# Third attention layer of a graph network on Trainium2: bfloat16 tables in three parts, locations spread by TensorE, more rows gathered in the sum

## The chip, the cores and the metric

The kernel is one program on one core of a Trainium2 chip. The metric is device time in microseconds (us), the median of the timed runs. Engine names are those of the profile: PE is TensorE (PEld its weight loads), DVE VectorE, ACT ScalarE, POOL GpSimd, SP the engine that issues most of the DMAs.

## The reference, cut to what matters

Four graph layers alternate with four feed-forward layers over 3125 nodes of width 256 and 50000 edges sorted by destination. Only the third graph layer is touched. It has 4 heads; its attention is a softmax over the edges of each destination and one self-loop per node:

```python
def _L2_gnn_ref(x, edge_index, W, att_src, att_dst, bias):
    h = (x @ W).reshape(N, HEADS, HEAD_DIM)
    a_src = jnp.einsum('nhd,hd->nh', h, att_src)
    a_dst = jnp.einsum('nhd,hd->nh', h, att_dst)
    e = jax.nn.leaky_relu(a_src[src] + a_dst[dst], 0.2)
    m = jax.ops.segment_max(e, dst, num_segments=N)
    e = jnp.exp(e - m[dst])
    denom = jax.ops.segment_sum(e, dst, num_segments=N)
    out = jax.ops.segment_sum((e / denom[dst])[:, :, None] * h[src], dst, num_segments=N)
    return out.reshape(N, HEADS * HEAD_DIM) + bias
```

## The kernel before

Nodes stand in NT = 25 tiles of 128 partitions. Edges are sorted into STEPS = 416 steps of 128, each step within one destination tile, and four steps make a group, so every loop below runs over SG = 104 groups (Q = 4). The layer `gnn2` runs five parts after each other, each closed by a barrier of all engines: `node_rows` (projection, and the table of rows written to DRAM as `g.tab`), `table_logits` (L952), `segment_max` (L1224), a few whole-array operations, and `late_sum` (L1092), then the closing arithmetic.

**table_logits** finds a_src[src] + a_dst[dst] for every edge without a gather. For a group n, DVE's `select` makes `sel_t`, a one-hot of the edge's place in its destination tile, from `locs`, a list of 512 places that a DMA has copied to all 128 partitions. ACT makes the one-hot `from_t` of the source's place within its tile in two operations, `measure` (`far`, the distance |slo - partition|) and a Relu. PE then multiplies, for each of the four steps, `from_t` by the table of all 25 tiles' source terms (100 columns, `ps_a`) and `sel_t` by the 8 columns of the destination tile (`ps_b`), all in float32. DVE's `choose` picks from the 100 columns those of the source's tile, `gather_up` sums them, `add` and `leak` finish the group. The tiles are double: index n % 2 for `sel_t`, `far`, `from_t`, `ps_a` and `ps_b`, n % 4 for the lists from DRAM. The order on each engine is written out by hand: ACT does `measure(n+1)` and then the Relu of n; DVE does `select(n+1)`, `choose(n)`, `leak(n-1)`, `gather_up(n)`, `add(n)`; PE does the eight products of n.

**The late gather.** The value rows h[src] are gathered from `g.tab` by POOL in groups of four indirect DMAs (`Late.gather`, L940) into a ring of four buffers, and SP stores each group to `slot_rows` (`Late.store`, L949), from where `late_sum` loads them. The 104 groups are split: LATE = (66, 75) puts 66 in `table_logits`, 9 in `segment_max` and 29 in `late_sum`. In `table_logits` SP spaces the stores along the loop, and a gather waits for the store four groups before it.

**late_sum** loads a group of rows (`sum_rows`), multiplies it by the weights (`msg`), and adds it up by one-hot products on PE and additions on DVE (L1210). From group FIRST = 24 on POOL does the multiplication of every third group (26 in all), and ahead of each it gathers one more group as long as any is left; AHEAD = 12 groups are gathered before that, one after the other, when POOL begins the part.

Of the kernel before, what the change touches and what calls it, by code (L numbers as in the profile page):

```python
# [6 lines left out]
ALU = mybir.AluOpType  # L7
ACT = mybir.ActivationFunctionType
F32 = mybir.dt.float32
# [30 lines left out]
Q = 4  # L40
ES = 57
BK = 40
LATE = (66, 75)
PUT0, PUT1, PUT2 = 24, 54, 360
CN = NT * P
CB = P * CN
# [905 lines left out]
def table_logits(nc, g, late, gathers, a_s, node_cols, logits, second):  # L952
# [3 lines left out]
    SG = STEPS // Q  # L956
    with Phase(nc) as ph:
        sb, ps, sem = ph.sb, ph.ps, ph.sem
        locs, slos = sb("locs", [P, Q, GP], BF16), sb("slos", [P, Q, GP], BF16)
        sel_t, far, from_t = (sb(n, [P, 2, Q, P], F32) for n in ("sel_t", "far", "from_t"))  # L960
        hi_i, hi = sb("hi_i", [P, STEPS], I32), sb("hi", [P, STEPS], F32)
        lane = sb("lane", [P, NT, H], F32)
        minus = sb("minus", [P, 1], F32)
        picked = sb("picked", [P, 2, Q, NT, H], F32)
        part, total = (sb(n, [P, 2, Q, H], F32) for n in ("part", "total"))
        ps_a, ps_b = ps("ps_a", [P, 2, 512]), ps("ps_b", [P, 2, 512])
        locs_in = [sem(f"locs_in{b}") for b in range(Q)]
        slos_in = [sem(f"slos_in{b}") for b in range(Q)]
        ready, laned, sel_set, far_set, from_set, made, chosen, parted, copied, summed, read = (sem(x) for x in (
            "ready", "laned", "sel_set", "far_set", "from_set", "made", "chosen", "parted", "copied", "summed", "read"))  # L970
        with nc.Block() as block:
            @block.gpsimd
            def _(pool):
                nc.gpsimd.iota(lane[:], [[1, NT], [0, H]], 0, 0, allow_small_or_imprecise_dtypes=True).then_inc(laned, 1)
                for n in range(gathers):
                    late.gather(pool, n)

            @block.sync
            def _(sp):
                kept = 0  # L980
                for n in range(SG):
                    b = n % Q
                    if n >= Q:
                        sp.wait_ge(sel_set, n - Q + 1)
                    sp.dma_start(locs[:, b, :], g.loc_slots[n * GP:(n + 1) * GP].partition_broadcast(P)).then_inc(locs_in[b], 16)
                    if n >= Q:
                        sp.wait_ge(far_set, n - Q + 1)
                    sp.dma_start(slos[:, b, :], g.slo_slots[n * GP:(n + 1) * GP].partition_broadcast(P)).then_inc(slos_in[b], 16)
                    while kept < min(gathers - 1, (n - 6) * gathers // SG):
                        late.store(sp, kept)  # L990
                        kept += 1
                while kept < gathers - 1:
                    late.store(sp, kept)
                    kept += 1

            @block.scalar
            def _(act):
                def measure(n):
                    b = n % Q
                    act.wait_ge(slos_in[b], 16 * (n // Q) + 16)  # L1000
                    if n >= 2:
                        act.wait_ge(from_set, n - 1)
                    nc.scalar.activation(far[:, n % 2, :, :].rearrange("p j e -> p (j e)"), slos[:, b, :], ACT.Abs, bias=minus[:]
                                         ).then_inc(far_set, 1)

                act.wait_ge(ready, 1)
                measure(0)
                for n in range(SG):
                    if n + 1 < SG:
                        measure(n + 1)  # L1010
                    act.wait_ge(far_set, n + 1)
                    if n >= 2:
                        act.wait_ge(made, n - 1)
                    nc.scalar.activation(from_t[:, n % 2, :, :], far[:, n % 2, :, :], ACT.Relu, scale=-1.0, bias=1.0).then_inc(from_set, 1)  # L1014

            @block.tensor
            def _(pe):
                table = a_s.rearrange("p t h -> p (t h)")
                for n in range(SG):
                    tiles = loaded(nc, mybir.EngineType.PE, g.tile_row, n * Q, Q, NT - 1)  # L1020
                    pe.wait_ge(sel_set, n + 1)
                    pe.wait_ge(from_set, n + 1)
                    if n >= 2:
                        pe.wait_ge(chosen, n - 1)
                        pe.wait_ge(summed, n - 1)
                    for j in range(Q):
                        nc.tensor.matmul(ps_a[:, n % 2, j * NT * H:(j + 1) * NT * H], from_t[:, n % 2, j, :], table, start=True, stop=True)  # L1027
                        ins = nc.tensor.matmul(ps_b[:, n % 2, j * P:j * P + 2 * H], sel_t[:, n % 2, j, :],
                                               node_cols[:, ds(tiles[j], 1), :].rearrange("p a c -> p (a c)"), start=True, stop=True)
                    ins.then_inc(made, 1)  # L1030

            @block.vector
            def _(dve):
                v = nc.vector

                def select(n):
                    b = n % Q
                    dve.wait_ge(locs_in[b], 16 * (n // Q) + 16)
                    if n >= 2:
                        dve.wait_ge(made, n - 1)  # L1040
                    v.tensor_scalar(sel_t[:, n % 2, :, :].rearrange("p j e -> p (j e)"), locs[:, b, :],
                                    g.pidx[:], None, ALU.is_equal).then_inc(sel_set, 1)

                def choose(n):
                    dve.wait_ge(made, n + 1)
                    if n >= 2:
                        dve.wait_ge(parted, n - 1)
                    for j in range(Q):
                        ins = v.scalar_tensor_tensor(picked[:, n % 2, j, :, :].rearrange("p t h -> p (t h)"), lane[:].rearrange("p t h -> p (t h)"),
                                                     hi[:, n * Q + j:n * Q + j + 1], ps_a[:, n % 2, j * NT * H:(j + 1) * NT * H],  # L1050
                                                     ALU.is_equal, ALU.mult)
                    ins.then_inc(chosen, 1)

                def gather_up(n):
                    dve.wait_ge(chosen, n + 1)
                    if n >= 2:
                        dve.wait_ge(summed, n - 1)
                    v.tensor_reduce(part[:, n % 2, :, :], picked[:, n % 2, :, :, :].rearrange("p j t h -> p j h t"), AX_X, ALU.add
                                    ).then_inc(parted, 1)

                def add(n):
                    both = ps_b[:, n % 2, :].rearrange("p (j c) -> p j c", c=P)
                    v.tensor_copy(second[:, n * Q:n * Q + Q, :], both[:, :, H:2 * H])
                    dve.wait_ge(parted, n + 1)
                    if n >= 2:
                        dve.wait_ge(read, n - 1)
                    v.tensor_tensor(total[:, n % 2, :, :], part[:, n % 2, :, :], both[:, :, 0:H], ALU.add).then_inc(summed, 1)

                def leak(n):
                    dve.wait_ge(summed, n + 1)  # L1070
                    v.scalar_tensor_tensor(logits[:, n * Q:n * Q + Q, :], total[:, n % 2, :, :], 0.2, total[:, n % 2, :, :], ALU.mult, ALU.max
                                           ).then_inc(read, 1)

                v.tensor_scalar(minus[:], g.pidx[:], -1.0, None, ALU.mult).then_inc(ready, 1)
                v.tensor_scalar(hi_i[:], g.src_a[:], 7, None, ALU.arith_shift_right).then_inc(ready, 1)
                dve.wait_ge(ready, 2)
                v.tensor_copy(hi[:], hi_i[:]).then_inc(ready, 1)
                dve.wait_ge(ready, 3)
                dve.wait_ge(laned, 1)
                select(0)  # L1080
                for n in range(SG):
                    if n + 1 < SG:
                        select(n + 1)
                    choose(n)
                    if n:
                        leak(n - 1)
                    gather_up(n)
                    add(n)
                leak(SG - 1)


def late_sum(nc, g, late, have, acc, extra, heads):  # L1092
# [2 lines left out]
    X = extra.shape[2]  # L1095
    C = D + X
    SG = STEPS // Q
    FIRST, AHEAD = 24, 12
    by_pool = [n >= FIRST and n % 3 == 2 for n in range(SG)]
    place, at = [], [0, 0]  # L1100
    for n in range(SG):
# [1737 lines left out]
```

## Time and profile before

| | us |
|---|---|
| median of 3 runs (6291.34 to 6297.23) | 6291.8 |
| the profiled execution | 6296.12 |
| its span | 6294.3 |

The span is what the profile covers; 1.8 us lie around it. The clock granted to PE over the whole span is 0.801 of full speed. In the view of the stretches PEclk gives it for each stretch: 0.50 is 1.2 GHz and 1.00 is 2.4 GHz. In the span, `table_logits` lies from 3716.7 to about 4082 us, `segment_max` from there to about 4140, and `late_sum` from 4153.5 to about 4434. One float32 matmul of the kernel appears as two records of PE and two of PEld, so 416 products of a kind count x832.

### The profile page before, as it was taken

To read this page: it belongs to the slowest core of one execution; us is meant where nothing else is said; L and a number is where in the kernel's file an instruction comes from. 1 tells how busy PE (TensorE), PEld (TensorE's weight loads), DVE (VectorE), ACT (ScalarE), POOL (GpSimd) and SP (SyncE) were. 2 spreads that over 40 slices of the span, in tenths; PEclk is the share of its full clock that TensorE was granted. 3 is DMA by queue.
4 is the path that set the end of the run, shared out by engine and by line. 5 is a ranking of instruction groups with operands and counts; after the bars stand their busy time and mean duration, and the time that the engine had idled before them with its cause. 6 is when DMAs were issued, how large, how long until landed. Compare 5 with 4: busy or idle time off the path is not lost. (4 is left out here: it accounts for less than half of the span.)

```text
span 6294.3 us, 79798 instructions
## 1 busy us (share of the span) xinstructions
PE 4679.4 (74%) x20787; PEld 3724.8 (59%) x20788; DVE 3260.5 (52%) x7885; ACT 1587.6 (25%) x4023; POOL 3311.4 (53%) x3054
## 2 busy tenths in 40 slices
PE   2877496999955639699985859947374888688768
PEld 2777364677534426477774749935363666476645
DVE  5655576323434437623330157778614677477654
ACT  1000194333200009401012323347231122122221
POOL 1777685777667748300003247666133777477610
PEclk9555597999987769899987955579587899799978
DMA  3999574000189967386655549878262888488800
GB/s 94 352 354 325 164 235 134 8 1 1 36 288 337 334 206 240 125 256 188 188 162 192 181 139 273 260 262 309 69 210 74 248 260 264 147 266 257 246 28 26
DMA packets 778188, 1217.86 MB, mean 193 GB/s; under 512 B 104953, under 2 KB 551834, under 8 KB 777782
## 3 DMA queue, kind: packets, MB, share of 16 engines
q1 hardware_dynamic: 396294, 581.00, 30.2%
q0 software_dynamic: 141376, 371.74, 19.6%
q10 hardware_dynamic: 240240, 261.92, 11.7%
q8 instruction: 113, 1.85, 0.1%
q14 instruction: 165, 1.35, 0.1%
HBM read 845.27 MB, written 368.57 MB: 193 GB/s over the span
## 5 line engine op out<-in xcount | busy, mean ns | idle before, releaser
L2208 POOL DMA_INDIRECT max_rows<-tab,src_r x784 | 743.3, 948 | 364.4 <-issue 226.3
L385 POOL DMA_INDIRECT counts<-put_n,put_at x400 | 553.3, 1383 | 217.0 <-issue 134.7
L1876 POOL DMA_INDIRECT moe_x<-xn,slot x100 | 97.5, 975 | 817.2 <-POOLq L98 787.4
L940 POOL DMA_INDIRECT late_rows<-tab,src_a x416 | 418.3, 1005 | 175.7 <-issue 111.3
L636 POOL DMA_INDIRECT logit_rows<-tab,src_a x416 | 425.4, 1022 | 126.7 <-issue 113.9
L636 POOL DMA_INDIRECT logit_rows<-tab_kv,src_a x416 | 398.9, 959 | 175.1 <-issue 118.3
L2314 DVE TENSOR_TENSOR_SCAN run<-same,run,ps_t 128x512 f32<-128x512 bf16 x392 | 479.0, 1264 | 0.9 <-PE ps_t L2249 0.9
L755 PE MATMUL ps_a<-msg,sel 128*128 128x264 f32 (+1 forms) x1664 | 419.3, 398 | 79.1 <-DVEq L687 45.4
L917 PE MATMUL ps_b<-q,sel_t 128*128 x832 | 310.0, 540 | 224.1 <-DVE sel_t L836 223.8
L1419 PE MATMUL ps_a<-side,blocks 128*128 128x512 f32 x1950 | 460.4, 392 | 0.7 <-PE ps_a L1419 0.6
L2239 PE MATMUL ps_e<-w,att 64*128 64x256 f32 x1568 | 439.3, 425 | 21.8 <-DMA att<-in_attr_t 16.7
L2283 ACT ACTIVATE back<-ps_b 128x512 f32<-128x512 f32 x392 | 215.3, 595 | 809.7 <-PE ps_b L2260 805.5
L755 PEld LDWEIGHTS ps_a<-msg,sel 128*128 128x128 f32 x1664 | 302.0, 191 | 196.1 <-DVE acc L701 66.5
L1419 PEld LDWEIGHTS ps_a<-side,blocks 128*128 128x128 f32 x1950 | 366.1, 188 | 83.1 <-issue 3.1
L2302 DVE TENSOR_TENSOR msg<-max_rows,ps_e 128x512 f32<-128x512 f32 x392 | 258.8, 685 | 282.5 <-DMA max_rows<-tab,src_r 189.5
L917 PEld LDWEIGHTS ps_b<-q,sel_t 128*128 128x128 f32 x832 | 215.2, 271 | 319.3 <-issue 279.4
L2239 PEld LDWEIGHTS ps_e<-w,att 64*128 64x128 f32 x1568 | 307.8, 207 | 105.5 <-issue 60.9
L917 PE MATMUL ps_b<-et,sel_t 128*128 x832 | 246.7, 370 | 123.6 <-DVE sel_t L836 69.9
L2249 PE MATMUL ps_t<-ident,msg 128*128 128x128 f32 x1568 | 235.6, 300 | 125.9 <-DVE msg L2302 125.4
L846 DVE CUSTOM_DVE_ANT_0 prod<-logit_rows,ps_b 128x256 f32<-128x256 f32 x416 | 150.6, 418 | 313.8 <-DMA logit_rows<-tab_kv,src_a 311.0
L1027 PE MATMUL ps_a<-a_s,from_t 128*128 128x100 f32 x832 | 302.7, 467 | 13.3 <-ACT from_t L1014 13.3
L573 PE MATMUL ps_o<-w,rows_t 128*128 128x256 f32 (+4 forms) x1000 | 298.1, 427 | 3.9 <-ACT rows_t L589 3.4
(463 smaller groups left out, 9845.3 us busy)
## 6 DMA issues: line engine op xcount, KB each, us to landing
blocks<-counts SPq DMA_DIRECT2D x390, 320.0 KB
slot_rows<-logit_rows ACTq DMA_DIRECT2D x208, 512.0 KB
edge_rows<-slot_rows SPq DMA_DIRECT2D x208, 512.0 KB
seg_rows<-back ACTq DMA_DIRECT2D x196, 512.0 KB
slot_rows<-late_rows SPq DMA_DIRECT2D x104, 512.0 KB
sum_rows<-slot_rows SPq DMA_DIRECT2D x104, 512.0 KB
counts<-zeros ACTq DMA_DIRECT2D x130, 320.0 KB
locs<-loc_slots SPq DMA_DIRECT2D x312, 128.0 KB
```

Of the source, the lines that this page charges most:

```text
L385: nc.gpsimd.indirect_dma_start(out=g.counts, out_offset=bass.IndirectOffsetOnAxis(ap=g.put_at[:, j:j + 1], axis=0), in_=g.put_n[:, j:j + 1 ...
L573: ins = nc.tensor.matmul(ps_o[:, (n % DEPTH) * NB + b, 0:c1 - c0], turned_rows(n, q), w[:, q // KD, q % KD, c0:c1], start=q == 0, stop=q = ...
L636: self.nc.gpsimd.indirect_dma_start(out=self.rows[:, (n % Q) * Q + j, :], out_offset=None, in_=table, in_offset=bass.IndirectOffsetOnAxis( ...
L755: nc.tensor.matmul(ps_a[:, n % 8, 0:C], sel[:, b % 2, j, :], rhs, start=True, stop=True).then_inc(summed, 1)
L917: ins = nc.tensor.matmul(product(b, j), sel_t[:, b % 2, j, :], node_cols[:, ds(tiles[j], 1), :].rearrange("p a c -> p (a c)"), start=True, ...
L940: self.nc.gpsimd.indirect_dma_start(out=self.rows[:, b * Q + j, :], out_offset=None, in_=self.g.tab, in_offset=bass.IndirectOffsetOnAxis(a ...
L1027: nc.tensor.matmul(ps_a[:, n % 2, j * NT * H:(j + 1) * NT * H], from_t[:, n % 2, j, :], table, start=True, stop=True)
L1419: ins = nc.tensor.matmul(ps_a[:, q % 2, :], blocks[:, k % RC, n % CH, :], both(side[:, n, :, :]), start=n == 0, stop=i == 0 and n == NT - 1)
L2208: nc.gpsimd.indirect_dma_start(out=rows[:, b * Q + j, :], out_offset=None, in_=table, in_offset=bass.IndirectOffsetOnAxis(ap=g.src_r[:, n ...
L2239: ins = t.matmul(ps_e[:, k, j * D:(j + 1) * D], att[:, b * Q + 2 * k + j, :], w[:], start=True, stop=True)
L2302: v.tensor_tensor(msg[:, s:s + 2, :], rows[:, s:s + 2, :], ps_e[:, k, :].rearrange("p (j d) -> p j d", j=2), ALU.add).then_inc(mixed, 1)
L2314: v.tensor_tensor_scan(run[:, b, c, :], same[:, b, :], ps_t[:, n % 2, c, :], run[:, (b - 1) % Q, c, GP - 1:GP], ALU.mult, ALU.max).then_in ...
```

## The change

Three things are altered, all in the third layer.

The table of source terms and the destination columns are split into three bfloat16 parts each (`thirds`: a rounded copy, the rounded remainder, the rounded remainder of that), ten DVE operations ahead of the loop. The one-hots become bfloat16, and each float32 product becomes three bfloat16 products that accumulate in PSUM.

The lists of places come by DMA to one partition only (`rows`, 1 KB each), and PE spreads them over 128 partitions by a product with a row of ones (`broadcast`, two products of 512 columns per group) into `ps_l` and `ps_s`; DVE's `select` and ACT's `measure` read them from PSUM. PE's order is `broadcast(0)`, `broadcast(1)`, then for each group its 24 products and `broadcast(n+2)`.

LATE becomes (55, 64) and AHEAD 15: 11 groups of the gather pass from `table_logits` to `late_sum`; `segment_max` keeps 9.

```diff
-LATE = (66, 75)
+LATE = (55, 64)
@@ table_logits, SP
-                        sp.wait_ge(sel_set, n - Q + 1)
-                    sp.dma_start(locs[:, b, :], g.loc_slots[n * GP:(n + 1) * GP].partition_broadcast(P)).then_inc(locs_in[b], 16)
-                    if n >= Q:
-                        sp.wait_ge(far_set, n - Q + 1)
-                    sp.dma_start(slos[:, b, :], g.slo_slots[n * GP:(n + 1) * GP].partition_broadcast(P)).then_inc(slos_in[b], 16)
+                        sp.wait_ge(spread, n - Q + 1)
+                    sp.dma_start(rows[:, b, 0, :], g.loc_slots[n * GP:(n + 1) * GP].rearrange("(a n) -> a n", a=1)).then_inc(rows_in[b], 16)
+                    sp.dma_start(rows[:, b, 1, :], g.slo_slots[n * GP:(n + 1) * GP].rearrange("(a n) -> a n", a=1)).then_inc(rows_in[b], 16)
@@ ACT
                 def measure(n):
-                    b = n % Q
-                    act.wait_ge(slos_in[b], 16 * (n // Q) + 16)
+                    act.wait_ge(spread, n + 1)
                     if n >= 2:
                         act.wait_ge(from_set, n - 1)
-                    nc.scalar.activation(far[...], slos[:, b, :], ACT.Abs, bias=minus[:]
+                    nc.scalar.activation(far[...], ps_s[:, n % 2, :], ACT.Abs, bias=minus[:]
                                          ).then_inc(far_set, 1)
@@ PE
+                def broadcast(n):
+                    b = n % Q
+                    pe.wait_ge(rows_in[b], 32 * (n // Q) + 32)
+                    if n >= 2:
+                        pe.wait_ge(sel_set, n - 1)
+                        pe.wait_ge(far_set, n - 1)
+                    nc.tensor.matmul(ps_l[:, n % 2, :], ones[:], rows[:, b, 0, :], start=True, stop=True)
+                    nc.tensor.matmul(ps_s[:, n % 2, :], ones[:], rows[:, b, 1, :], start=True, stop=True).then_inc(spread, 1)
+                pe.wait_ge(ready, 1)
+                broadcast(0)
+                broadcast(1)
+                pe.wait_ge(thirds, 10)
                 for n in range(SG):
...
                     for j in range(Q):
-                        nc.tensor.matmul(ps_a[...], from_t[:, n % 2, j, :], table, start=True, stop=True)
-                        ins = nc.tensor.matmul(ps_b[...], sel_t[:, n % 2, j, :], node_cols[:, ds(tiles[j], 1), :]..., start=True, stop=True)
+                        for c in range(3):
+                            nc.tensor.matmul(ps_a[...], from_t[:, n % 2, j, :], table[:, c, :, :]..., start=c == 0, stop=c == 2)
+                        for c in range(3):
+                            ins = nc.tensor.matmul(ps_b[...], sel_t[:, n % 2, j, :], columns[:, ds(tiles[j], 1), c, :]..., start=c == 0, stop=c == 2)
                     ins.then_inc(made, 1)
+                    if n + 2 < SG:
+                        broadcast(n + 2)
@@ DVE
                 def select(n):
-                    dve.wait_ge(locs_in[b], 16 * (n // Q) + 16)
+                    dve.wait_ge(spread, n + 1)
...
-                    v.tensor_scalar(sel_t[...], locs[:, b, :],
+                    v.tensor_scalar(sel_t[...], ps_l[:, n % 2, :],
                                     g.pidx[:], None, ALU.is_equal).then_inc(sel_set, 1)
+                v.tensor_copy(table[:, 0, :, :], a_s).then_inc(thirds, 1)
+                v.tensor_copy(columns[:, :, 0, :], node_cols[:]).then_inc(thirds, 1)
+                dve.wait_ge(thirds, 2)
+                v.tensor_tensor(left[:, 0, :, :], a_s, table[:, 0, :, :], ALU.subtract).then_inc(thirds, 1)
+                v.tensor_tensor(rest[:, 0, :, :], node_cols[:], columns[:, :, 0, :], ALU.subtract).then_inc(thirds, 1)
...
@@ late_sum
-    FIRST, AHEAD = 24, 12
+    FIRST, AHEAD = 24, 15
```

## Rows read from the trace of the kernel before

**Rows 1.** Stretches: length, busy time per engine (instructions), PEclk, DMA share, GB/s.
```profile
core 0: us, PE busy (x) PEld busy (x) DVE busy (x) ACT busy (x) POOL busy (x), PEclk, DMA share, GB/s
3800.00:4079.00 279.00, 279.00 (x1309) 279.00 (x1309) 208.19 (x735) 106.09 (x160) 198.81 (x207) 0.50 0.92 275
4084.00:4140.00 56.00, 7.44 (x32) 5.89 (x32) 21.99 (x14) 4.49 (x17) 44.40 (x36) 0.56 0.53 174
4365.00:4434.00 69.00, 60.13 (x244) 43.56 (x243) 65.38 (x142) 55.94 (x168) 18.58 (x10) 1.00 0.71 231
```
**Rows 2.** Groups in 3720:4084: operation, count | busy us, mean ns | idle before, releaser.
```profile
L1027 PE MATMUL ps_a<-a_s,from_t 128*128 128x100 f32 x832 | 302.7, 467 | 13.3 <-ACT from_t L1014 13.3
L1028 PEld LDWEIGHTS ps_b<-cols,sel_t 128*128 128x128 f32 x832 | 227.3, 333 | 0.0
L1049 DVE SCALAR_TENSOR_TENSOR picked<-lane,hi,ps_a 128x100 f32<-128x100 f32 x416 | 104.6, 313 | 94.3 <-PE ps_b L1028 94.3
L1003 ACT ACTIVATE far<-slos,minus 128x512 f32<-128x512 bf16 x104 | 75.1, 722 | 141.8 <-DMA slos<-slo_slots 141.2
L1014 ACT ACTIVATE from_t<-far 128x512 f32<-128x512 f32 x104 | 65.3, 628 | 81.2 <-PE ps_b L1028 80.8
```
**Rows 3.** Timeline of the first group: start us, us, engine, line, operation, idle before.
```profile
3715.51 0.26 DVE L2123 TENSOR_TENSOR cols<-a_s,cols 128x100 f32<-128x100 f32 x1 [12.78 <-PEq L98]
3717.38 0.38 DVE L1077 CAST hi<-hi_i 128x416 f32<-128x416 int32 x1
...
3723.35 0.61 ACT L1014 ACTIVATE from_t<-far 128x512 f32<-128x512 f32 x1
...
3724.07 0.50 PEld L1027 LDWEIGHTS ps_a<-a_s,from_t 128*128 128x128 f32 x2 [13.70 <-issue]
```
**Rows 4.** Timeline of one group in the middle, and the last products of the loop.
```profile
3901.26 0.48 PE L1028 MATMUL ps_b<-cols,sel_t 128*128 x2
3901.77 1.00 DVE L1049 SCALAR_TENSOR_TENSOR picked<-lane,hi,ps_a 128x100 f32<-128x100 f32 x4 [0.90 <-PE ps_b L1028]
3901.83 0.63 ACT L1014 ACTIVATE from_t<-far 128x512 f32<-128x512 f32 x1 [1.13 <-PE ps_b L1028]
3903.80 0.64 DVE L1041 TENSOR_SCALAR sel_t<-locs,pidx 128x512 f32<-128x512 bf16 x1
...
4078.75 0.48 PE L1028 MATMUL ps_b<-cols,sel_t 128*128 x2
```
**Rows 5.** The page's groups: two that read 512 PSUM columns, one 128-column product.
```profile
L2283 ACT ACTIVATE back<-ps_b 128x512 f32<-128x512 f32 x392 | 215.3, 595 | 809.7 <-PE ps_b L2260 805.5
L2302 DVE TENSOR_TENSOR msg<-max_rows,ps_e 128x512 f32<-128x512 f32 x392 | 258.8, 685 | 282.5 <-DMA max_rows<-tab,src_r 189.5
L1940 PE MATMUL ps_h<-xs_t,wf 128*128 128x128 f32 x1368 | 174.9, 278 | 0.0
```
**Rows 6.** DMA issues in 3717:4084, with sizes, and the waits that they cause there.
```profile
locs<-loc_slots SPq DMA_DIRECT2D x104, 128.0 KB
slos<-slo_slots SPq DMA_DIRECT2D x104, 128.0 KB
...
POOL late_rows L940 <- DMA slot_rows<-late_rows: 35.7, 29, 6.7
```
**Rows 7.** POOL's timeline in late_sum: gathers, and multiplications (first, last gathering one, last).
```profile
4154.20 0.95 POOL L940 DMA_INDIRECT late_rows<-tab,src_a  x1 [14.97 <-POOLq L98]
...
4224.23 0.94 POOL L940 DMA_INDIRECT late_rows<-tab,src_a  x1 [0.30 <-issue]
4235.68 1.91 POOL L1118 TENSOR_TENSOR msg<-sum_rows,extra 128x1024 f32<-128x1024 f32 x1 [10.50 <-PE ps_a L1189]
...
4364.46 1.92 POOL L1118 TENSOR_TENSOR msg<-sum_rows,extra 128x1024 f32<-128x1024 f32 x1
...
4425.23 1.91 POOL L1118 TENSOR_TENSOR msg<-sum_rows,extra 128x1024 f32<-128x1024 f32 x1 [4.65 <-PE ps_a L1189]
```

More of the change, by code:

```diff
@@ L958, in table_logits @@
         sb, ps, sem = ph.sb, ph.ps, ph.sem
-        locs, slos = sb("locs", [P, Q, GP], BF16), sb("slos", [P, Q, GP], BF16)
-        sel_t, far, from_t = (sb(n, [P, 2, Q, P], F32) for n in ("sel_t", "far", "from_t"))
+        rows = sb("rows", [1, Q, 2, GP], BF16)
+        ones = sb("ones", [1, P], BF16)
+        sel_t, far, from_t = (sb(n, [P, 2, Q, P], BF16) for n in ("sel_t", "far", "from_t"))
+        table = sb("table", [P, 3, NT, H], BF16)
+        columns = sb("columns", [P, NT, 3, 2 * H], BF16)
+        left, rest = sb("left", [P, 2, NT, H], F32), sb("rest", [P, 2, NT, 2 * H], F32)
         hi_i, hi = sb("hi_i", [P, STEPS], I32), sb("hi", [P, STEPS], F32)
@@ L965, in table_logits @@
         part, total = (sb(n, [P, 2, Q, H], F32) for n in ("part", "total"))
[L966 to L970, printed above, removed]
+        ps_a, ps_b, ps_l, ps_s = (ps(n, [P, 2, 512]) for n in ("ps_a", "ps_b", "ps_l", "ps_s"))
+        rows_in = [sem(f"rows_in{b}") for b in range(Q)]
+        ready, laned, thirds, sel_set, far_set, from_set, made, chosen, parted, copied, summed, read, spread = (sem(x) for x in (
+            "ready", "laned", "thirds", "sel_set", "far_set", "from_set", "made", "chosen", "parted", "copied", "summed", "read", "spread"))
         with nc.Block() as block:
@@ L998, in measure @@
                 def measure(n):
-                    b = n % Q
-                    act.wait_ge(slos_in[b], 16 * (n // Q) + 16)
+                    act.wait_ge(spread, n + 1)
                     if n >= 2:
                         act.wait_ge(from_set, n - 1)
-                    nc.scalar.activation(far[:, n % 2, :, :].rearrange("p j e -> p (j e)"), slos[:, b, :], ACT.Abs, bias=minus[:]
+                    nc.scalar.activation(far[:, n % 2, :, :].rearrange("p j e -> p (j e)"), ps_s[:, n % 2, :], ACT.Abs, bias=minus[:]
                                          ).then_inc(far_set, 1)
-                act.wait_ge(ready, 1)
+                act.wait_ge(ready, 2)
                 measure(0)
@@ L1017, in _ @@
             def _(pe):
-                table = a_s.rearrange("p t h -> p (t h)")
+                def broadcast(n):
[10 more added lines that the diff above has]
+                pe.wait_ge(thirds, 10)
                 for n in range(SG):
@@ L1026, in _ @@
                     for j in range(Q):
-                        nc.tensor.matmul(ps_a[:, n % 2, j * NT * H:(j + 1) * NT * H], from_t[:, n % 2, j, :], table, start=True, stop=True)
-                        ins = nc.tensor.matmul(ps_b[:, n % 2, j * P:j * P + 2 * H], sel_t[:, n % 2, j, :],
-                                               node_cols[:, ds(tiles[j], 1), :].rearrange("p a c -> p (a c)"), start=True, stop=True)
+                        for c in range(3):
+                            nc.tensor.matmul(ps_a[:, n % 2, j * NT * H:(j + 1) * NT * H], from_t[:, n % 2, j, :],
+                                             table[:, c, :, :].rearrange("p t h -> p (t h)"), start=c == 0, stop=c == 2)
+                        for c in range(3):
+                            ins = nc.tensor.matmul(ps_b[:, n % 2, j * P:j * P + 2 * H], sel_t[:, n % 2, j, :],
+                                                   columns[:, ds(tiles[j], 1), c, :].rearrange("p a c -> p (a c)"),
+                                                   start=c == 0, stop=c == 2)
                     ins.then_inc(made, 1)
+                    if n + 2 < SG:
+                        broadcast(n + 2)
             @block.vector
@@ L1036, in select @@
                 def select(n):
-                    b = n % Q
-                    dve.wait_ge(locs_in[b], 16 * (n // Q) + 16)
+                    dve.wait_ge(spread, n + 1)
                     if n >= 2:
                         dve.wait_ge(made, n - 1)
-                    v.tensor_scalar(sel_t[:, n % 2, :, :].rearrange("p j e -> p (j e)"), locs[:, b, :],
+                    v.tensor_scalar(sel_t[:, n % 2, :, :].rearrange("p j e -> p (j e)"), ps_l[:, n % 2, :],
                                     g.pidx[:], None, ALU.is_equal).then_inc(sel_set, 1)
@@ L1072, in leak @@
                                            ).then_inc(read, 1)
+                v.memset(ones[:], 1.0).then_inc(ready, 1)
                 v.tensor_scalar(minus[:], g.pidx[:], -1.0, None, ALU.mult).then_inc(ready, 1)
                 v.tensor_scalar(hi_i[:], g.src_a[:], 7, None, ALU.arith_shift_right).then_inc(ready, 1)
-                dve.wait_ge(ready, 2)
+                dve.wait_ge(ready, 3)
                 v.tensor_copy(hi[:], hi_i[:]).then_inc(ready, 1)
-                dve.wait_ge(ready, 3)
+                v.tensor_copy(table[:, 0, :, :], a_s).then_inc(thirds, 1)
[3 more added lines that the diff above has]
+                v.tensor_tensor(rest[:, 0, :, :], node_cols[:], columns[:, :, 0, :], ALU.subtract).then_inc(thirds, 1)
+                dve.wait_ge(thirds, 4)
+                v.tensor_copy(table[:, 1, :, :], left[:, 0, :, :]).then_inc(thirds, 1)
+                v.tensor_copy(columns[:, :, 1, :], rest[:, 0, :, :]).then_inc(thirds, 1)
+                dve.wait_ge(thirds, 6)
+                v.tensor_tensor(left[:, 1, :, :], left[:, 0, :, :], table[:, 1, :, :], ALU.subtract).then_inc(thirds, 1)
+                v.tensor_tensor(rest[:, 1, :, :], rest[:, 0, :, :], columns[:, :, 1, :], ALU.subtract).then_inc(thirds, 1)
+                dve.wait_ge(thirds, 8)
+                v.tensor_copy(table[:, 2, :, :], left[:, 1, :, :]).then_inc(thirds, 1)
+                v.tensor_copy(columns[:, :, 2, :], rest[:, 1, :, :]).then_inc(thirds, 1)
+                dve.wait_ge(ready, 4)
                 dve.wait_ge(laned, 1)
```

## The prediction

> **What bounds the kernel now.** I read the stretches first, then the groups by line, then single groups of the timeline. The stretch 3800 to 4079 lies inside `table_logits`: PE is busy for all of its 279.00 us, at half clock (1.2 GHz), while DVE, ACT and POOL have slack [rows 1]. So this part is PE's. The groups say the same from the other side: DVE's idle time before `choose` and ACT's before the Relu end with PE's last product, and PE itself waited for ACT once, at the start [rows 2]. The loop runs from the first weight load at 3724.07 us to the end of the last product at 4078.75 + 0.48 [rows 3, 4]: 355.2 us, or 3.415 us for each of 104 groups. A group has 16 records (two for each of eight float32 products), so a record takes 0.213 us, which is 256 cycles at 1.2 GHz for 100 columns and for 8 alike: not the columns set the pace but the load of the 128-column stationary, twice over.
>
> In `segment_max` POOL's 36 gathers fill 44.4 of 56 us [rows 1]; in `late_sum` POOL and DVE share the pace, and while POOL gathers it is POOL that is late (below).
>
> **Part 1: the products.** A group now has 24 bfloat16 products instead of 8 float32 ones. No bfloat16 product stands in the trace, so each is bounded. If the load sets the pace and goes once instead of twice, it is half a float32 record, 0.107 us [rows 2]. If the load is hidden, 100 columns take 100 / 1.2 GHz = 0.083 us. From above: a 128-column float32 record at full clock took 174.9 / 1368 = 0.128 us [rows 5], for a load and a product. I take 0.095, midway between the first two, because both are worked out from this very loop at its own clock: 24 x 0.095 = 2.28 us, with 1.76 to 3.07 as ends (1.76 is 12 x 0.083 + 12 x 0.064, half of 0.128 as the pace of an 8-column product).
>
> The Trainium skill (TensorE: Matmul & The Clock Gate, "Weight-path perf modes") states that a 128-column load of a type other than float32 gets a fast form by itself, measured at about twice the speed. By it the loads would be hidden and the sum would be the lower end, near 1.8 us; no run here shows it yet.
>
> **Part 2: the spreading.** Two products of 512 columns per group at 1.2 GHz are 2 x 0.427 = 0.853 us on PE (0.43 at full clock). One row of contraction does not shorten them: 512 columns have to pass. They replace 208 DMAs of 128 KB by 208 of 1 KB [rows 6]. PE waited for none of the old ones, so their removal gives the bound nothing; POOL's 35.7 us of waits for stores may shrink, also off the path.
>
> **Part 3: the order, where I expect the time to go.** ACT works in order: `measure(n+1)`, then the Relu of n. `measure(n+1)` now needs `broadcast(n+1)`, and PE issues that only after the products of n-1. PE's products of n need the Relu of n. So nothing of a group overlaps with the next on these two engines: products of n-1, `broadcast(n+1)`, `measure(n+1)`, Relu of n, products of n. Before, `measure` was fed by a DMA four groups ahead and no such loop existed. Two PSUM tiles for `ps_s` do not help, since the order on PE and on ACT is what ties them. Queued behind the waiting `measure` is the Relu, and PE waits for that, with its next `broadcast` behind. One turn of this loop:
>
> - Relu's end to the first load: 3723.35 + 0.61 to 3724.07, 0.11 us [rows 3];
> - 24 products, 2.28; two broadcasts, 0.85;
> - last product to reader: the second record of the pair at 3901.26 begins about 3901.43 (0.48 in all, 0.314 each) and ACT starts at 3901.83 [rows 4], so 0.39 after the columns have passed;
> - `measure` from PSUM: not in the trace; ACT's 512-column copy out of PSUM took 0.595, `measure` from SBUF 0.722 [rows 2, 5]; I take 0.60, as the source is the same;
> - Relu, 0.63 [rows 2].
>
> Together 4.86 us, and 104 x 4.86 = 505 us against 355: **+150 us**. The ends of Part 1 give 4.34 and 5.65 us, so 451 and 588 us, +96 and +232. PE stood at half clock when it never paused; now it pauses some 1.7 us per group, and I leave it there.
>
> DVE hides: from the start of `choose` at 3901.77 to the next `select` at 3903.80 are 2.03 us [rows 4]; `select` from PSUM I price at 0.685, DVE's 512-column operation with a PSUM operand [rows 5]. That is 2.72 us of 4.86. If that cover went, the loop would be 283 us, a rival below. The ten operations of `thirds` cost 0.26 to 0.38 each, under 4 us, between 3717.76 and the Relu's end at 3723.96 [rows 3], when PE has nothing to do anyway; uncovered, they cost those 4 us. SP now waits for `spread` instead of `sel_set` and `far_set`; behind it are the stores that POOL's gathers wait for, now 54 instead of 65 in a longer loop, so nobody is late for them.
>
> **Part 4: the gathers.** `table_logits` has 220 instead of 264; POOL had the room before and has more now, so nothing is gained there. `segment_max` keeps 36 gathers and its time. `late_sum` pays. POOL's gathers before its first multiplication are (12 + 1) x 4 = 52, from 4154.20 to 4225.17, 1.365 us each; then it is idle 10.50 us [rows 7]. Twelve more take 16.4 us, so the first multiplication comes 5.9 us later. From the first multiplication (4235.68) to the 17th, the last with a gather ahead of it (4364.46), are 16 intervals of 8.05 us; from there to the last (4425.23) nine of 6.75 [rows 7]. 25 instead of 17 now gather, eight more intervals at 1.30: 10.4 us. Sum: **+16 us**, from 6 (intervals free) to 25 (SP, which has to place 15 stores instead of 12 among the first 24 loads, holds the loads behind a store whose gather is late).
>
> **Sum.** 150 + 16 = 166 us on the profiled execution: 6296.1 + 166 = 6462. That execution is 4.3 us above the median, so I forecast 6291.8 + 166 = 6458 us.
>
> **Rivals.**
>
> 1. *Hidden loads.* The loop of Part 3, at its lower end of 4.34 us: +96 + 16, 6404 us. For it: nothing in the rows but the arithmetic of columns. Against: in this loop a load was never hidden behind 100 columns [rows 2]. Chance 0.21. The skill's rule above leads here.
> 2. *Full clock.* The broadcasts pass 1024 columns without a pause, and PE rises to 2.4 GHz. Then 24 x 0.064 + 0.43 + 0.11 + 0.39 + 1.23 = 3.70 us, 385 us: +30 + 16, 6337 us. For it: `late_sum`, with long products, runs at 1.00 [rows 1]. Against: this loop stays at 0.50 without any idle time, and the change adds idle time. Chance 0.07.
> 3. *No change.* ACT's two operations find cover, and PE alone sets the pace: 3.13 (at 0.095) to 3.42 us (at 0.107), so -29 to +1, with the 16 of `late_sum` 6279 to 6308, about 6292 us. Against: the two orders of Part 3. Chance 0.04.
> 4. *Faster, DVE bound.* In DVE's queue `select`, `choose` and `gather_up` make 2.72 us. If PE's and ACT's turn falls below that, the loop ends with DVE: 283 - 355 + 16 = -56, 6235 us. It decides below a turn of 2.72 us, and needs the turn without ACT's 1.23 and loads nearly free (24 x 0.073 + 0.85 + 0.11). For it: all of DVE's idle time ends with PE now [rows 2]. Chance 0.08.
>
> **How the numbers follow.** The forecast has 0.60. The range runs from 6335 to 6550: from the full clock, over hidden loads, to the upper end of Part 1 with 25 us in `late_sum` (232 + 25 = +257). It leaves out rivals 3 and 4 (0.12) and some 0.06 above. About 0.2% is what a measurement of this kernel tells from no change; faster by more than that 0.08, within it 0.04, slower 0.88.
>
> **What would show it.** ACT's idle time before `far` ends with PE's `ps_s` in every group, and PE's before `ps_a` ends with ACT's `from_t` 104 times instead of once, some 1.7 us each, 180 us in all. A group takes 4.3 to 5.7 us, PEclk 0.50. POOL's first multiplication in `late_sum` stands 87 us after its first gather, and 24 intervals near 8 us follow. I am wrong in Part 3 if groups come faster than 3.4 us or PE's idle time ends elsewhere; wrong in Part 1 if the 24 products take less than 1.8 or more than 3.1 us.

## The result, and the profile after

The changed kernel takes 6373.38 us (median of 6 runs, 6364.41 to 6377.99) against 6292.01 before: a ratio of 1.0126, 95% interval 1.0113 to 1.0139, so +81 us. Forecast were +166, with a range of 6335 to 6550. The direction and the place were right; the size was about twice too large.

The profiled execution took 6370.91 us, its span 6369.3, 75.0 more than before. The stretches of the changed kernel, as in [rows 1]:

```profile
3800.00:4100.00 300.00, 201.50 (x1906) 131.52 (x1904) 202.99 (x662) 88.07 (x147) 148.11 (x157) 0.50 0.43 139
4143.00:4200.00 57.00, 7.45 (x32) 5.89 (x32) 24.00 (x21) 4.49 (x17) 42.97 (x35) 0.50 0.50 165
4290.00:4510.00 220.00, 168.05 (x660) 121.07 (x661) 183.35 (x389) 162.01 (x483) 162.03 (x131) 0.98 0.92 325
```

PE, which was busy for all of 279 us of the loop, is busy for 201.50 of 300 now, still at 0.50. The DMA share fell from 0.92 to 0.43. No engine is full: the loop has become longer and emptier. The waits of the loop say who waits for whom (us in total, times, longest):

```profile
ACT far L1003 <- PE ps_s L1025: 302.6, 103, 8.2
PEld ps_a L1040 <- issue: 226.9, 103, 2.3
POOL late_rows L940 <- DMA slot_rows<-late_rows: 150.2, 45, 3.7
PE ps_a L1040 <- ACT from_t L1014: 137.0, 102, 1.4
DVE picked L1066 <- PE ps_b L1043: 136.9, 103, 1.8
```

`far` waited for a DMA before; it now waits for PE's broadcast in every group. PE waited for ACT once before; it now does 102 times. (`issue` names no releaser: before PE's loads it is the time in which PE's sequencer itself waits.) POOL's gathers stand still behind stores that SP spaces along the longer loop.

One group of the timeline shows the whole turn (start, us, engine, line):

```profile
3900.23 0.62 ACT L1014 ACTIVATE from_t<-far 128x512 bf16<-128x512 bf16 x1
...
3900.91 0.22 PEld L1040 LDWEIGHTS ps_a<-table,from_t 128*128 128x128 bf16 x3 [2.22 <-issue]
...
3902.39 0.31 PE L1043 MATMUL ps_b<-columns,sel_t 128*128 x3
...
3902.64 0.59 PE L1024 MATMUL ps_l<-rows,ones 1*128 1x512 bf16 x1
...
3903.03 0.63 PE L1025 MATMUL ps_s<-rows,ones 1*128 1x512 bf16 x1
...
3903.70 0.69 ACT L1003 ACTIVATE far<-ps_s,minus 128x512 bf16<-128x512 f32 x1 [2.86 <-PE ps_s L1025]
...
3904.29 0.62 ACT L1014 ACTIVATE from_t<-far 128x512 bf16<-128x512 bf16 x1
...
3904.97 0.22 PEld L1040 LDWEIGHTS ps_a<-table,from_t 128*128 128x128 bf16 x3 [2.22 <-issue]
```

Products from 3900.91, broadcasts from 3902.64, `measure` at 3903.70, Relu to 3904.91, next products at 3904.97: each starts when the one before has ended, 4.06 us a turn. Over the loop, from the first load at 3720.94 to the end of the last product at 4142.27, the loop takes 421.3 us against 355.2 [rows 3, 4].

The groups of the loop (busy us, mean ns | idle before, releaser):

```profile
L1040 PE MATMUL ps_a<-table,from_t 128*128 128x100 bf16 x1248 | 166.4, 271 | 138.8 <-ACT from_t L1014 137.0 <-DVE sel_t L1058 1.4 <-issue 0.4
L1058 DVE TENSOR_SCALAR sel_t<-ps_l,pidx 128x512 bf16<-128x512 f32 x104 | 77.5, 746 | 0.0
L1003 ACT ACTIVATE far<-ps_s,minus 128x512 bf16<-128x512 f32 x103 | 70.8, 688 | 294.5 <-PE ps_s L1025 294.4
L1014 ACT ACTIVATE from_t<-far 128x512 bf16<-128x512 bf16 x104 | 64.4, 620 | 0.0
```

In `late_sum` POOL's timeline, as in [rows 7]: first gather, first multiplication, last one with a gather ahead of it, last of all.

```profile
4215.96 0.95 POOL L940 DMA_INDIRECT late_rows<-tab,src_a  x1 [15.00 <-POOLq L98]
...
4305.47 1.91 POOL L1150 TENSOR_TENSOR msg<-sum_rows,extra 128x1024 f32<-128x1024 f32 x1 [4.23 <-DMA sum_rows<-slot_rows]
...
4494.35 1.99 POOL L1150 TENSOR_TENSOR msg<-sum_rows,extra 128x1024 f32<-128x1024 f32 x1 [0.32 <-PE ps_a L1221]
4502.01 1.91 POOL L1150 TENSOR_TENSOR msg<-sum_rows,extra 128x1024 f32<-128x1024 f32 x1 [5.68 <-PE ps_a L1221]
```

From the first gather to the last multiplication are 286.05 us against 271.03. So the span's +75.0 is +66.2 in the loop and +15.0 in `late_sum`; the loop began 3.1 us earlier, and the rest, -3.1, is spread over the seams.

### The profile page after: what moved, and what is told of

It reads as the page before. It is cut to its first block and busy times, and to the rows that moved or that the text cites. A ratio compares the mean times of both kernels' runs of the same rounds, so it can differ in the third digit from the quotient of the medians.

```text
span 6369.3 us, 82824 instructions
## 1 busy us (share of the span) xinstructions
PE 4609.1 (72%) x21827; PEld 3560.2 (56%) x21828; DVE 3280.4 (52%) x7896; ACT 1568.3 (25%) x4023; POOL 3314.0 (52%) x3054
## 5 line engine op out<-in xcount | busy, mean ns | idle before, releaser
L1221 PE MATMUL ps_a<-msg,sel 128*128 128x265 f32 x832 | 215.7, 406 | 110.9 <-DVE msg L1150 76.5
```

## The experiments

**Theory.** The loop is a ring: `measure(n+1)` stands ahead of the Relu of n on ACT and needs `broadcast(n+1)`, which stands behind the products of n-1 on PE, and PE's products of n need the Relu. Rivals: the 24 products themselves are longer; the broadcasts overload PE; some other hand-over (DVE's `select`, PE's sequencer) makes the pauses. Below, the loop is read from the first to the last start of PE's loads into `ps_a` (420.9 us in the changed kernel).

**1. The ring cut on ACT (e1).**

```diff
                 for n in range(SG):
-                    if n + 1 < SG:
-                        measure(n + 1)
                     act.wait_ge(far_set, n + 1)
...
                     nc.scalar.activation(from_t[...], far[...], ACT.Relu, scale=-1.0, bias=1.0).then_inc(from_set, 1)
+                    if n + 1 < SG:
+                        measure(n + 1)
```

> The changed kernel with one exchange in ACT's order: the Relu of n goes ahead of measure(n+1). Theory of the turn (products, broadcast, measure, Relu in series): the Relu of n no longer waits for broadcast(n+1), PE finds its one-hots ready, and a group costs what DVE needs, 2.03 + 0.75 us for choose to add and select, so 2.8 to 2.9 instead of 4.05: the loop falls from 421 to about 297 us, the kernel to about 6250. Rival (the pauses come from another link, for example DVE's select or PE's own sequencer): groups stay above 3.5 us, the kernel above 6315.

Measured: 6238.29 us, ratio to the kernel before 0.9901 (0.9884 to 0.9918). The loop takes 277.3 us, 2.67 a group. PE's loads into `ps_a` in that run, from the view by tile (count, shortest, median and longest ns, first and last start):

```profile
L1040 PEld LDWEIGHTS ps_a<-table,from_t x1248: 102/113/148, 3727.4 to 4004.7; 128*128 128x128 bf16 x179
```

And two of its waits over the loop (us in total, times, longest):

```profile
PEld ps_a L1040 <- DVE sel_t L1058: 97.8, 103, 1.7
...
DVE picked L1066 <- PE ps_b L1043: 1.1, 1, 1.1
```

The stretch 3730 to 3990 us of that run, in the columns of [rows 1]:

```profile
3730.00:3990.00 260.00, 250.75 (x2523) 163.48 (x2522) 259.97 (x870) 127.73 (x194) 194.84 (x206) 0.50 0.65 208
```

PE waits for DVE's `select` in every group, DVE waits for PE once, and DVE is busy for 259.97 of 260 us: the loop is now DVE's, and a little shorter than the 2.8 to 2.9 us a group that had been expected. The exchange of two lines is worth 135 us (6373.38 - 6238.29) and turns +1.3% into -1.0%. The loop alone is 143.6 us shorter; `late_sum` is 8.0 us longer (294.08 from POOL's first gather to its last multiplication), for a reason that no run shows.

**2. The ring cut on PE (e9).** ACT's order stays as in the change; `broadcast(n+2)` moves ahead of the products of n.

```diff
                     tiles = loaded(nc, mybir.EngineType.PE, g.tile_row, n * Q, Q, NT - 1)
+                    if n + 2 < SG:
+                        broadcast(n + 2)
                     pe.wait_ge(sel_set, n + 1)
...
                     ins.then_inc(made, 1)
-                    if n + 2 < SG:
-                        broadcast(n + 2)
```

> The changed kernel with one exchange in PE's order: broadcast(n+2) goes ahead of the products of n instead of behind them; ACT's order stays as in the change. Theory: either order cuts the ring. measure(n+1) then finds its broadcast issued before the products of n-1, and the loop falls to DVE's pace as in the run with the Relu first, 2.67 us a group, 278 us: the kernel within 6230 to 6260. Rival (what the first run cured was ACT's order as such, for example a slow far-to-Relu hand-over): the loop stays near 421 us, the kernel near 6370.

Measured: 6228.6 us, ratio 0.9907 (0.9890 to 0.9923), the loop 276.8 us:

```profile
L1042 PEld LDWEIGHTS ps_a<-table,from_t x1248: 103/105/148, 3725.3 to 4002.1; 128*128 128x128 bf16 x179
```

Cutting the ring at its other joint gives the same loop within 0.5 us, with DVE busy for all of 260 us from 3730 to 3990. It is the ring, not one hand-over in it; and since every broadcast is still there, the broadcasts do not overload PE either.

**3. Spreading alone (e6):** the kernel before, float32 tables and products, with `rows`, `ones`, `broadcast`, `ps_l` and `ps_s` of the change.

```diff
-                    nc.scalar.activation(far[...], slos[:, b, :], ACT.Abs, bias=minus[:]
+                    nc.scalar.activation(far[...], ps_s[:, n % 2, :], ACT.Abs, bias=minus[:]
...
                     ins.then_inc(made, 1)
+                    if n + 2 < SG:
+                        broadcast(n + 2)
```

> The kernel before with the spreading alone: float32 tables and products, the split of the gathers as before. Theory: the turn in series is 0.06 + 3.41 (eight float32 products) + 1.06 (broadcasts to the start of measure) + 1.21 (measure and Relu) = 5.7 us, the loop 597 us, the kernel about 6534. Rival (PE's work alone counts): 3.41 + 0.82 = 4.23 us, 440 us, about 6377.

Measured: 6540.36 us, ratio 1.0389 (1.0372 to 1.0406), +243.5; the loop 603.3 us, 5.8 a group.

```profile
L1036 PEld LDWEIGHTS ps_a<-a_s,from_t x832: 285/333/338, 3730.6 to 4333.9; 128*128 128x128 f32 x167
```

The sum of the turn holds with other products in it; PE's work alone (4.23 us) does not explain it.

**4. The three parts alone (e5):** the changed kernel with the lists by DMA to 128 partitions again.

```diff
...
-                    sp.dma_start(rows[:, b, 1, :], g.slo_slots[...].rearrange("(a n) -> a n", a=1)).then_inc(rows_in[b], 16)
+                    sp.dma_start(slos[:, b, :], g.slo_slots[...].partition_broadcast(P)).then_inc(slos_in[b], 16)
...
-                    if n + 2 < SG:
-                        broadcast(n + 2)
```

> The changed kernel without the spreading: three bfloat16 parts and the new split of the gathers, but the lists come by DMA to all 128 partitions as before. Theory: measure is fed by DMA again, so nothing ties PE's groups together; PE needs 1.73 us, DVE 2.03 + 0.48, so the loop falls to 265 to 310 us, where POOL's 220 gathers (1.36 us each, 299 us) or the DMAs may end last: 6236 to 6265. Rival (the 24 products are what lengthened the loop): the loop stays above 355 us, the kernel above 6307.

Measured: 6245.06 us, ratio 0.9918 (0.9902 to 0.9935), the loop 281.6 us. The 24 products lengthen nothing: without the ring this part of the change gains 52 us, the cost of the new split of the gathers included. What the spreading adds once the ring is cut is small at most: the loop takes 277.3 us with it (e1) and 281.6 without, and the intervals of the two kernels' ratios overlap.

```profile
L1031 PEld LDWEIGHTS ps_a<-table,from_t x1248: 102/116/148, 3723.6 to 4005.2; 128*128 128x128 bf16 x179
```

**5. The split of the gathers alone (e4), and taken back in the changed kernel (e7).**

```diff
-LATE = (66, 75)
+LATE = (55, 64)
...
-    FIRST, AHEAD = 24, 12
+    FIRST, AHEAD = 24, 15
```

> The kernel before with only the split of the gathers changed: LATE (55, 64) and AHEAD 15. Theory: PE sets the pace of table_logits, so 44 gathers fewer there gain nothing, and late_sum pays 15 us as it does in the changed kernel: about 6307. Rival (the DMA traffic of the gathers slowed that loop, or late_sum's cost is made by the changed loop ahead of it): 6292 or less.

Measured: 6318.49 us, ratio 1.0034 (1.0023 to 1.0046), +21.6. The loop is as long as before, 354.3 us of load starts. `late_sum`, from POOL's first gather at 4161.75 to its last multiplication at 4445.8, takes 284.05 us, +13.0:

```profile
L1027 PEld LDWEIGHTS ps_a<-a_s,from_t x832: 288/333/338, 3732.8 to 4087.1; 128*128 128x128 f32 x167
...
L1118 POOL TENSOR_TENSOR msg<-sum_rows,extra x26: 1908/1912/1928, 4250.2 to 4445.8; 128x1024 f32<-128x1024 f32 x26
```

The other 8 us stand ahead of the loop: its first load comes at 3732.8 us instead of 3724.07, after a program that is the same. Why is open (see the end).

> The changed kernel with the split of the gathers as before: LATE (66, 75), AHEAD 12. Theory: the loop is held by the ring and POOL has 150 us of waits in it, so 44 more gathers there cost nothing and late_sum gives back the 15 us (13 in the run of the gathers alone): 6355 to 6362. Rival (POOL's gathers load the DMA rings that the loop needs): no gain.

Measured: 6350.49 us, ratio 1.0098 (1.0081 to 1.0115), 64 above the kernel before of the same comparison where the change is 81 above; 63 to 70 had been expected. The loop keeps its 420.8 us with 44 gathers more in it, and `late_sum` goes back to 270.55 us (4216.35 to 4486.9). The split costs the changed kernel some 15 us in `late_sum` and buys nothing as long as the ring holds the loop. Whether it buys anything once the ring is cut was not run.

```profile
L1150 POOL TENSOR_TENSOR msg<-sum_rows,extra x26: 1910/1915/2150, 4297.6 to 4486.9; 128x1024 f32<-128x1024 f32 x26
```

**6. What sets the pace of the products: fewer products (e2), fewer columns (e3), no addresses (e10), narrow loads (e11).** All four are the changed kernel, ring included, so a change in the time of the 24 products shows in full. Each was timed once, and is read from the loop of that one profile.

```diff
-                        for c in range(3):
+                        for c in range(1):
...
-                                             table[:, c, :, :].rearrange("p t h -> p (t h)"), start=c == 0, stop=c == 2)
-                        for c in range(3):
+                                             table[:, c, :, :].rearrange("p t h -> p (t h)"), start=True, stop=True)
+                        for c in range(1):
...
```

> The changed kernel with 8 of the 24 products: the second and third parts of both tables are left out of the sums. Theory: the products lie in the turn in full, so a group falls by two thirds of their time: 1.15 us at the 1.72 us measured in the changed kernel (1.52 at the 2.28 that was forecast), the loop to 302 us, the kernel to about 6253. Rival (the broadcasts and ACT's two operations make the turn, the products run beside them): no change.

Measured: 6259.45 us; the loop 309.5 us, 1.07 us a group less for 16 products and for the 8 address operations that go with them (a destination column's address comes from a register). They lie in the turn in full.

```diff
-                            nc.tensor.matmul(ps_a[:, n % 2, j * NT * H:(j + 1) * NT * H], from_t[:, n % 2, j, :],
-                                             table[:, c, :, :].rearrange("p t h -> p (t h)"), start=c == 0, stop=c == 2)
+                            u = NT if c == 0 else 12
+                            nc.tensor.matmul(ps_a[:, n % 2, j * NT * H:(j * NT + u) * H], from_t[:, n % 2, j, :],
+                                             table[:, c, 0:u, :].rearrange("p t h -> p (t h)"), start=c == 0, stop=c == 2)
```

> The changed kernel with 48 instead of 100 columns in the products of the second and third part by the source tables: tiles 12 to 24 get the first part alone. It asks what sets the pace of a product. If the columns do (52 columns at 1.2 GHz are 0.043 us, eight such products a group), a group falls by 0.35 us, the loop by 36 us. If the weight load or the issue does, nothing moves.

Measured: 6368.21 us, the loop 420.9 us as in the change:

```profile
L1041 PEld LDWEIGHTS ps_a<-table,from_t x1248: 102/116/148, 3721.4 to 4142.3; 128*128 128x128 bf16 x179
L1041 PE MATMUL ps_a<-table,from_t x1248: 214/242/248, 3721.4 to 4142.4; 128*128 128x48 bf16 x119, 128*128 128x100 bf16 x60
```

That the turn does not move does not mean that the columns cost nothing. One step of a group, in the change and in this run:

```profile
3901.36 0.41 PE L1040 MATMUL ps_a<-table,from_t 128*128 128x100 bf16 x3
3901.57 0.31 PE L1043 MATMUL ps_b<-columns,sel_t 128*128 x3
3901.73 0.41 PE L1040 MATMUL ps_a<-table,from_t 128*128 128x100 bf16 x3
```

```profile
3901.87 0.33 PE L1041 MATMUL ps_a<-table,from_t 128*128 128x100 bf16 x3
3902.02 0.37 PE L1044 MATMUL ps_b<-columns,sel_t 128*128 x3
3902.25 0.33 PE L1041 MATMUL ps_a<-table,from_t 128*128 128x100 bf16 x3
```

With two of three products narrower, the first `ps_b` starts 0.15 us after the first `ps_a` instead of 0.21; but the next step starts after 0.38 us, as it did after 0.37. What the columns give back is lost again at the `ps_b` products, which need their addresses. The next run leaves the addresses out.

```diff
-                                                   columns[:, ds(tiles[j], 1), c, :].rearrange("p a c -> p (a c)"),
+                                                   columns[:, 7, c, :],
```

> The changed kernel with the destination columns always read from tile 7, so that PE computes no address: every edge then gets a wrong destination term. It asks what sets the pace of the 24 products, since the columns do not. If PE's sequencer sets it, the 12 address operations of 46 ns a group (1248 in the loop) go and a group falls by up to 0.55 us, the loop by up to 57 us. If the weight load sets it, nothing moves.

Measured: 6342.34 us; the loop 387.3 us, 0.32 us a group less. In the change PE's sequencer computes 1248 addresses of 46 ns. Their records start mostly 0.12 us apart, so three make 0.37 us, the length of the steps above, and twelve 1.49 us of the 1.73: they set the pace there. Without them six products follow in 0.33 us, 0.055 on average. From the changed kernel's line of `ps_b`, and from the timeline of this run:

```profile
L1043 PEldq FUSED_REGOPS  x1248: 46/46/46, 3721.0 to 4142.0; - x179
```

```profile
3900.33 0.41 PE L1040 MATMUL ps_a<-table,from_t 128*128 128x100 bf16 x3 [1.34 <-issue]
3900.53 0.27 PE L1043 MATMUL ps_b<-columns,sel_t 128*128 128x8 bf16 x3
3900.66 0.41 PE L1040 MATMUL ps_a<-table,from_t 128*128 128x100 bf16 x3
```

```diff
-                            nc.tensor.matmul(ps_a[:, n % 2, j * NT * H:(j + 1) * NT * H], from_t[:, n % 2, j, :],
-                                             table[:, c, :, :].rearrange("p t h -> p (t h)"), start=c == 0, stop=c == 2)
+                            m = P if c == 0 else 32
+                            nc.tensor.matmul(ps_a[0:m, n % 2, j * NT * H:(j + 1) * NT * H], from_t[:, n % 2, j, 0:m],
+                                             table[:, c, :, :].rearrange("p t h -> p (t h)"), start=True, stop=True)
...
-                            ins = nc.tensor.matmul(ps_b[:, n % 2, j * P:j * P + 2 * H], sel_t[:, n % 2, j, :],
+                            m = P if c == 0 else 32
+                            ins = nc.tensor.matmul(ps_b[0:m, n % 2, j * P:j * P + 2 * H], sel_t[:, n % 2, j, 0:m],
...
-                                                   start=c == 0, stop=c == 2)
+                                                   start=True, stop=True)
```

> The changed kernel with 32 instead of 128 columns in the weight loads of 16 of the 24 products (second and third part): the sums of the first 32 edges of a step are then wrong and the parts are left out for the others. If the load sets the pace (0.07 us for 128 columns), a group falls by up to 16 x 0.05 = 0.8 us, the loop by up to 83 us. If the issue of instructions sets it, nothing moves.

Measured: 6511.2 us; the loop 549.5 us. Neither expectation held: a group is not cheaper but dearer, by 1.24 us. The edit also lets every product start a sum of its own; the run with one part alone does that too and is not slowed.

```profile
L1041 PEld LDWEIGHTS ps_a<-table,from_t x1248: 101/103/117, 3727.9 to 4277.4; 128*32 128x32 bf16 x119, 128*128 128x128 bf16 x60
```

One step of it, from the timeline:

```profile
3904.00 0.52 PE L1041 MATMUL ps_a<-table,from_t 128*128 128x100 bf16 x3 [1.34 <-issue]
3904.45 0.34 PE L1045 MATMUL ps_b<-columns,sel_t 128*128 x3
3904.72 0.55 PE L1041 MATMUL ps_a<-table,from_t 128*128 128x100 bf16 x3
```

The single records inside these lines start 0.17 us apart where the width goes from 128 to 32, 0.06 from 32 to 32, and 0.22 where it goes back to 128; for `ps_b` it is 0.12, 0.05 and 0.10. In the change the first three are 0.04, 0.08 and 0.08. So it is the change of width that is dear here, not the narrow load behind another narrow one; why a change of width costs this, no run shows.

**7. The ring cut on ACT, with another split (e8).**

```diff
-LATE = (55, 64)
+LATE = (57, 63)
...
-    FIRST, AHEAD = 24, 15
+    FIRST, AHEAD = 24, 16
```

> The run with the Relu first, with another split of the gathers: LATE (57, 63), AHEAD 16, so 57 groups in table_logits, 6 instead of 9 in segment_max, 41 in late_sum. From the trace of that run: POOL idles 8.3 us at the end of table_logits, so two groups more fit there; segment_max is POOL's for some 15 us behind the last work of the other engines, so three groups fewer shorten it by up to 15 us; late_sum pays about 1.3 us for one more. Expected: about 10 us below the 6238 of that run. Rival (another engine or SP's stores end segment_max as late): no change or up to 5 us slower.

Measured: 6228.89 us, ratio 0.9892 (0.9876 to 0.9909). The median is 9.4 us lower than with the Relu first alone, as expected, but the two intervals overlap: these runs do not tell the splits apart. In the two profiles the way from the loop's last product to `late_sum`, which holds `segment_max`, is 12.5 us shorter (61.4 instead of 73.9), and `late_sum` is 7.0 us longer (301.1 instead of 294.1) where 1.3 had been expected. What is shown is that all four kernels without the ring (e1, e9, e5 and e8) beat the kernel before, by 0.8 to 1.1%.

## Why the prediction was right or wrong

**The bound before and the ring (Part 3): right.** The waits that were named came, `far` for `ps_s` in every group and PE for `from_t` 102 times, and either cut of the ring opens it. PE then no longer waits for `from_t`; `far` still waits for `ps_s` in every group (144.6 us over the loop of e1, 103 times), but that wait no longer holds the loop, since DVE is busy throughout. PE's clock stayed at 0.50 as forecast, so the rival of the full clock fell. The no-change and DVE-bound rivals needed the ring to be absent. It is when it is cut that the DVE-bound one comes true: 2.67 us a group, 2.72 had been worked out, though `select` took 0.746 in the change instead of 0.685.

**The step that failed: the price of a product in Part 1.** I took 0.095 us, 2.28 for 24. The trace shows them from 3900.91 to the first broadcast at 3902.64, 1.73 us or 0.072 each, below my lower end of 1.76 and below the 1.8 that I had set as a sign of being wrong in Part 1. The reasoning failed, not only the choice: I gave 24 products one price, midway between a halved float32 load (0.107) and 100 columns (0.083). Neither set the pace. In the loop the address operations did, which I had not priced at all; without them the 24 products take 0.32 us less a group. And what is left is shorter than my lower end: six products with their loads take 0.33 us, where that end has 0.44, since three products of 8 columns start within 0.13 us in that run and not within 0.19. The rival of hidden loads, given 0.21, was the nearer one: 4.34 us a turn and 6404 us. Its 1.76 for the products meets the 1.73 partly by luck, as no addresses are in it.

The Trainium skill (TensorE: Matmul & The Clock Gate, "Weight-path perf modes") had the sign: a 128-column load that is not float32 at about twice the speed. Half of 0.107 is 0.053, as an estimate from that page of the Trainium skill, beside 0.055 measured without addresses; that 0.055 is a mean over products of 100 and of 8 columns, so the closeness may be chance.

**The second term: from the broadcasts to ACT.** I had 0.85 + 0.39 = 1.24; it was 3902.64 to 3903.70, 1.06 us. I took the 0.39 from a product with 8 columns; behind two broadcasts of 512, at the 0.85 that I had for them, 0.21 is left for it. Which of the two was too dear, no run separates: the second broadcast starts 0.39 us after the first, where I had 0.427. `measure` and Relu were 1.21 against 1.23, the hand-over to the first load 0.06 against 0.11. So of the miss of 0.80 us a group (4.86 - 4.06) 0.55 is the products and 0.18 this term; over 104 groups 83 us, which is the whole difference between +150 and +66.

**Part 4: right in mechanism, its sum partly by luck.** +16 forecast, +15.0 measured. The first multiplication came 8.0 us later (5.9 forecast), and from there to the last one it took 7.0 us more (10.4 forecast; 24 intervals of 7.87 us instead of 8.05): two misses that nearly cancel. `segment_max` kept its time (69.6 us from POOL's first gather to `late_sum`, 70.0 before). **The costs at nothing held:** the ten operations of `thirds` were over at 3719.6 and the loop began earlier than before, not later; that the removed list DMAs buy this loop nothing fits the ring, though no run adds them back to it.

**The chances.** 0.88 for slower was borne out. The likeliest price should have been that of the hidden loads: a weight load in a new type is a new operation, and half of a float32 record was an upper bound for it rather than a middle.

## What to carry to other kernels

Before a producer is moved onto an engine that also consumes its product two steps on, write the in-order queues of all engines side by side and look for a ring: double buffers do not help where the order of the instructions closes it, and one exchange of two lines opens it (135 us here). Price the new instruction in its new type by a run, or carry both ends at equal weight; and count the address operations of a product whose operand is indexed by a register, since short products cannot hide them (0.32 us a group here). And where shortening an instruction changes nothing, look whether something else has taken over the pace before calling it free.

## What the runs showed that was not expected

- Products whose width went back and forth between 128 and 32 columns made the loop 128.6 us longer (549.5 against 420.9), with the time at the changes of width. Cause open.
- The loop did not move when two thirds of the `ps_a` products went from 100 to 48 columns (420.9 us both): the products got shorter, and the address operations held the pace.
- Parts that no edit touched move: the first load of this layer lies between 3718.5 (e2) and 3732.8 us (e4) in these kernels, although all that runs before it is the same program. Each is a single profile, so what moves it stays open; but 14 us is 0.2%, and it is why a cost of some 13 us, such as that of the split, is read from its own stretch and not from the total.
